# Convolution: last 50 columns by output-channel halves, whole-row transfers, six banks for the inverse, sums ahead of the second bank

**Profile.** One profiled execution on the slowest core, in us unless ns is written; L12 is line 12 of the kernel. 1 busy time (PEld: TensorE's weight loads), 2 busy tenths in 40 slices (PEclk: granted clock), 3 DMA queues, 4 the chain that ended last, 5 costly groups with the idle time before them and its releaser, 6 DMA issues. The chain is left out here.

```text
span 1181.6 us, 29582 instructions
## 1 busy us (share of the span) xinstructions
PE 989.4 (84%) x12310; PEld 703.0 (59%) x12310; DVE 840.4 (71%) x1939; ACT 529.4 (45%) x933; POOL 543.5 (46%) x508
## 2 busy tenths in 40 slices
PE   3588979799897979989798998879889797988956
PEld 0236738476574846657384765738567474856746
DVE  5668595776858678696867878586775968778541
ACT  2245363543636354463635446363543726344341
POOL 3555271734627163372716346271642817254271
PEclk9669999999999999999999999999999999999878
DMA  9929299596997969799896979979597996979093
GB/s 326 338 86 272 83 260 286 147 282 189 298 255 207 290 186 273 216 291 264 224 272 186 280 227 295 243 210 286 160 288 212 269 283 179 285 205 286 2 288 75
DMA packets 396580, 274.76 MB, mean 233 GB/s; under 512 B 130912, under 2 KB 396064, under 8 KB 396192
## 3 DMA queue, kind: packets, MB, share of 16 engines
q1 hardware_dynamic: 394432, 271.92, 83.4%
q0 software_dynamic: 1056, 0.54, 0.3%
q10 hardware_dynamic: 960, 0.41, 0.1%
HBM read 137.02 MB, written 134.75 MB: 230 GB/s over the span
## 5 line engine op out<-in xcount | busy, mean ns | idle before, releaser
L358 PE MATMUL bank<-wconv,gn 128*128 128x192 f16 (+2 forms) x5904 | 425.3, 233 | 6.9 <-DVE gn L794 4.9
L358 PEld LDWEIGHTS bank<-wconv,gn 128*128 128x128 f16 x5904 | 402.8, 100 | 36.9 <-issue 28.8
L826 DVE BATCH_NORM_STATS2 stats<-img 128x6 f32<-128x512 f32 x512 | 309.5, 678 | 26.9 <-DMA img<-in_x_dram 26.9
L713 POOL TENSOR_TENSOR img<-img,half 128x512 f32<-128x512 f32 x192 | 238.9, 1272 | 194.6 <-ACT half L640 193.6
L961 DVE TENSOR_TENSOR img<-bank,img 128x512 f32<-128x512 f32 x320 | 201.3, 683 | 91.0 <-PE bank L493 90.7
L640 ACT ACTIVATE half<-bank 128x512 f32<-128x512 f32 x192 | 107.7, 596 | 186.7 <-PE bank L493 184.9
L780 DVE SCALAR_TENSOR_TENSOR img<-bank,nu,img 128x512 f32<-128x512 f32 x144 | 97.4, 694 | 124.6 <-PE bank L358 122.9
L691 POOL TENSOR_TENSOR gn<-half,gn 128x512 f16<-128x512 f32 x144 | 150.2, 1043 | 75.9 <-ACT gn L570 75.6
L493 PE MATMUL bank<-shared,et 32*128 32x512 f32 x1024 | 148.2, 660 | 42.8 <-DVE img L961 40.8
L395 PE MATMUL bank<-img,cf 128*32 128x512 f32 x1024 | 138.0, 661 | 52.1 <-DMA img<-in_x_dram 34.6
L697 POOL TENSOR_TENSOR erow<-erow,ecol 32x260 f32<-32x260 f32 x16 | 10.9, 680 | 303.1 <-ACT ecol L578 303.1
(11 more groups left out here) (114 smaller groups left out, 800.5 us busy)
## 6 DMA issues: line engine op xcount, KB each, us to landing
img<-in_x_dram SPq DMA_DIRECT2D x72, 1024.0 KB, 11.3
out_dram<-img SPq DMA_DIRECT2D x64, 1024.0 KB, 9.4
out_dram<-img SPq DMA_DIRECT2D x64, 520.0 KB, 6.5
out_dram<-img SPq DMA_DIRECT2D x64, 504.0 KB, 9.1
img<-in_x_dram SPq DMA_DIRECT2D x56, 520.0 KB, 4.9
img<-in_x_dram SPq DMA_DIRECT2D x56, 504.0 KB, 7.2
img<-in_mix_dram SPq DMA_DIRECT2D x2, 1024.0 KB, 6.7
halo<-img POOLq DMA_DIRECT2D x32, 16.5 KB, 4.5
```

What stands on the lines that cost most here:

```text
L358: last = nc.tensor.matmul(conv_ps(u)[:, at:at + (hi - lo) * C], gn[:, gh, j, 2 - a:2 - a + P], wconv[:, wh, a, lo * C:hi * C], start=(j == ...
L713: nc.gpsimd.tensor_tensor(part, part, half[:, copied % 3, :], ALU.add).then_inc(x1_pool, 1)
L826: last = nc.vector.bn_stats(stats[:, c, :], img[k][:, :, c, :])
```

**Timings so far.**

| what | value |
|---|---|
| time, median of 3 runs | 1188.81 us (1185.98 to 1193.03) |
| time of the profiled execution | 1183.38 us |
| its span | 1181.6 us |
| TensorE matmul busy | 989.4 us (84%), 12310 instructions |
| weight load busy (overlaps) | 703.0 us (59%) |
| VectorE busy | 840.4 us (71%) |
| ScalarE, GpSimd busy | 529.4 us (45%), 543.5 us (46%) |
| convolution matmuls (L358) | 5904, busy 425.3 us |
| DMA queue of the images | 394432 packets, 271.92 MB, 83.4% of the 16 engines' span |

**Reference program.**

```python
# x: (16, 32, 256, 256) f32; per sample, in two layers
x = x + L0(_gn(x), w_real, w_imag)   # fft2, 16 x 16 low modes mixed over channels, real part of ifft2
x = x + L1(_gn(x), weight, bias)     # 3 x 3 convolution by FFT of size 512, cropped around the centre, + bias
# _gn: group norm of 16 groups of 2 channels over (2, 256, 256)
# L1: out = sp[:, :, 127:383, 127:383] + bias
# sp is nonzero only up to row and column 257, so the image rows and columns from 0 to 130 alone get a convolution
```

**Modification.** The first five units stay 16 columns x 32 channels. Columns 80 to 129 become two units (32 and 18 columns) for the channels 16 to 31 and two for 0 to 15, again nine units, but 53 pieces in place of 41: the last 16 become 28, whose moving operand has at most 96 columns. The tap weights lie as [tap, channel half, column, 16 channels], and the edge gets its own copy. All image transfers have whole rows; those of the upper row half wait for unit 7 (channels 16 to 31) and unit 9. From the fourth burst on the inverse goes through six banks in turn, and the fourth burst stands ahead of the last nine pieces. The sums of the moments go ahead of unit 1's pieces.

```diff
-        wconv = sb("wconv", [P, 2, K3, 8 * C], f16)
+        wconv = sb("wconv", [P, 2, K3, 2, TAPW, C // 2], f16)
+        wedge = sb("wedge", [P, 2, 2, 2, P], f16)
...
-        PIECES = [(u, j) for u in range(9) for j in range(4 * u, min(4 * u + 5, NBLK))]
-        SLOTS = [0, 5, 10, 5, 5, 16]
+        UNITS = [(None, 16 * u, 16) for u in range(5)] + [(oh, w0, nw) for oh in (1, 0) for w0, nw in ((80, 32), (112, 18))]
+        def blocks(m):
+            oh, w0, nw = UNITS[m]
+            return range(w0 // 4, min((w0 + nw) // 4, NBLK - 1) + 1)
+        PIECES = [(m, j) for m in range(9) for j in blocks(m)]
+        SLOTS = [0, 5, 10, 5, 5, 28]
...
-        SBANK = [(2, 3, 6, 7) if b < 3 else (0, 1, 2, 3) if b % 2 else (6, 7, 4, 5) for b in range(8)]
-        DRAINED = [None, 0, 1, 2, None, 3, 4, 5]
+        SBANK = [(2, 3, 6, 7)] * 3 + [(0, 1, 2, 3), (6, 7, 0, 1), (4, 5, 2, 3), (6, 7, 0, 1), (4, 5, 2, 3)]
+        DRAINED = [None, 0, 1, 2, 3, None, 4, 5]
...
-                for q in QS:
-                    send(q, OUTW, W, right_stored[q])
                 if load:
                     sp.wait_ge(halo_in, 32 * n)
-                    for q in QS:
-                        sp.wait_ge(right_stored[q], 16 * n)
-                        fetch_part(q, OUTW, W)
...
-                sp.wait_ge(conv_added, 9 * n)
-                send(QS[0], 0, OUTW, left_stored[QS[0]])
-                for i, q in enumerate(QS):
-                    if load:
-                        sp.wait_ge(left_stored[q], 16 * n)
-                        fetch_part(q, 0, OUTW)
-                    for to in QS[1:3] if i == 0 else QS[3:4] if i == 1 else ():
-                        send(to, 0, OUTW, left_stored[to])
+                for pair, units in ((QS[0:2], 7), (QS[2:4], 9)):
+                    sp.wait_ge(conv_added, 9 * (n - 1) + units)
+                    for q in pair:
+                        sp.dma_start(outr[n - 1, 0, q], img[1 - k][:, 0, 8 * q:8 * q + 8, :]).then_inc(high_stored[q], 16)
+                    for q in pair:
+                        if load:
+                            sp.wait_ge(high_stored[q], 16 * n)
+                            fetch(n + 1, 1 - k, 0, q)
...
+                chans = C if oh is None else C // 2
+                at, size = (4 * (j - 1 - j0) + lo) * chans, (hi - lo) * chans
...
+                    w = wconv[:, wh, a, :, lo:hi, :].rearrange("p h v o -> p v h o") if oh is None else wconv[:, wh, a, oh, lo:hi, :]
...
-                    pe.wait_ge(s_copied, N_ACT * n + act_done(7))
...
-                    pe.wait_ge(x1_dve, N_DVE * n)
-                    pe.wait_ge(s_copied, N_ACT * n)
+                    pe.wait_ge(s_copied, N_ACT * prev + act_done(7))
...
-                        if i >= 1:
+                        if i == 3:
+                            conv_slot(prev, 2, 0, 5)
+                        elif i >= 1:
                             conv_slot(prev, i - 1)
                 pe.wait_ge(moments_ready, n + 1)
                 nc.tensor.matmul(bank[2][:, 0:P], ones[:, :], moments[:, :, :, :], start=True, stop=True).then_inc(sums_mm, 1)
+                if has_prev:
+                    conv_slot(prev, 2, 5)
...
-                    elif b == 4:
+                    elif b == 5:
                         if has_prev:
                             pe.wait_ge(conv_added, 9 * n)
...
-                conv_run(0, 3)
+                conv_run(0, 5)
                 over_h(0)
-                conv_run(3, 5)
+                conv_run(5, 9)
                 over_h(1)
                 over_w(2)
                 over_w(3)
-                conv_run(5, 7)
+                conv_run(9, 14)
                 over_h(2)
...
-                conv_run(7, 16)
-                for b in range(3, 8):
+                conv_run(14, 19)
+                over_h(3)
+                conv_run(19, 28)
+                for b in range(4, 8):
                     over_h(b)
...
                     .then_inc(moments_ready, 1)
-                conv_add_of(1)
...
                 nc.vector.tensor_scalar(col(sc, VE), col(sc, VAR), 0.0, EPS, ALU.max, ALU.add).then_inc(var_ready, 1)
+                conv_add_of(1)
                 rsqrt(RS, VE, var_ready, dev_ready)
...
                     if b == 1:
                         conv_add_of(5)
+                    elif b == 2:
+                        conv_add_of(6)
                     elif b == 3:
                         advance(9, "variance")
-                        conv_add_of(6)
+                    elif b == 4:
+                        advance(1, "over")
                         conv_add_of(7)
                         conv_add_of(8)
-                        advance(1, "over")
```

More of the change, by code:

```diff
@@ L102, in bass_spectral_then_conv, with wtaps @@
         edge_ps = bank[6][:, 0:2 * NBLK].rearrange("p (i j) -> p i j", i=2)
+        def wtaps(part):
+            return wconv[:, part].rearrange("p a h v o -> p (a h) (v o)")
         NU0, RNU0, NU1, RNU1, ALPHA, BETA, NUV, NUV2, NUM, BIAS_CD = range(10)
@@ L179, in bass_spectral_then_conv @@
         low_stored = [sem(f"low_stored{q}") for q in range(4)]
-        right_stored = [sem(f"right_stored{q}") for q in range(4)]
-        left_stored = [sem(f"left_stored{q}") for q in range(4)]
+        high_stored = [sem(f"high_stored{q}") for q in range(4)]
         act_step = sem("act_step")
@@ L184, in bass_spectral_then_conv @@
         dve_setup = sem("dve_setup")
-        PIECES = [(u, j) for u in range(9) for j in range(4 * u, min(4 * u + 5, NBLK))]
-        SLOTS = [0, 5, 10, 5, 5, 16]
-        assert sum(SLOTS) == len(PIECES) == 41
+        UNITS = [(None, 16 * u, 16) for u in range(5)] + [(oh, w0, nw) for oh in (1, 0) for w0, nw in ((80, 32), (112, 18))]
[4 more added lines that the diff above has]
+        SLOTS = [0, 5, 10, 5, 5, 28]
+        assert sum(SLOTS) == len(PIECES) == 53
         BURSTS = [(a, t) for t in (1, 0) for a in range(4)]
-        SBANK = [(2, 3, 6, 7) if b < 3 else (0, 1, 2, 3) if b % 2 else (6, 7, 4, 5) for b in range(8)]
-        DRAINED = [None, 0, 1, 2, None, 3, 4, 5]
+        SBANK = [(2, 3, 6, 7)] * 3 + [(0, 1, 2, 3), (6, 7, 0, 1), (4, 5, 2, 3), (6, 7, 0, 1), (4, 5, 2, 3)]
+        DRAINED = [None, 0, 1, 2, 3, None, 4, 5]
         DVE_J = [(0, 1, 2) if b % 2 else (0, 1) for b in range(8)]
@@ L212, in conv_ps @@
         def conv_ps(u):
-            return bank[4 + u % 2]
+            return bank[4 + u % 2][:, :]
         CORNER = [(4 * k, min(4 * k + 4, NBLK)) for k in range(9)]
@@ L219, in bass_spectral_then_conv @@
         outr = out.rearrange("b (q c) (t p) w -> b t q p c w", q=4, t=2)
-        FIRST_LOAD, NEXT_LOAD = 32, 48
         LAST = samples - 1
@@ L266, in turn_over @@
             def turn_over(n, k, load):
[L268 to L273, removed]
                 sp.wait_ge(x1_dve, N_DVE * (n - 1) + dve_done(4))
                 sp.wait_ge(x1_pool, N_ACT * (n - 1) + act_done(4))
+                if n == samples:
+                    sp.wait_ge(halo_in, 32 * n)
                 for q in QS:
@@ L282, in turn_over @@
                     sp.dma_start(erow[:, i, :], img[1 - k][i:i + 1, 1, :, 0:OUTW]).then_inc(erow_in, 16)
-                sp.wait_ge(x1_dve, N_DVE * n)
-                sp.wait_ge(x1_pool, N_ACT * n)
-                for q in QS:
-                    send(q, OUTW, W, right_stored[q])
                 if load:
                     sp.wait_ge(halo_in, 32 * n)
-                    for q in QS:
-                        sp.wait_ge(right_stored[q], 16 * n)
-                        fetch_part(q, OUTW, W)
                     sp.wait_ge(packed_first, 2 * n)
@@ L316, in _ @@
                 sp.wait_ge(low_stored[q], 16 * samples)
-                sp.wait_ge(right_stored[q], 16 * samples)
-                sp.wait_ge(left_stored[q], 16 * samples)
+                sp.wait_ge(high_stored[q], 16 * samples)
             sp.wait_ge(edge_stored, 16 * samples)
@@ L339, in conv_edge, with conv_piece @@
                     src = gn[:, gh, j0:NBLK, OUTW - a:OUTW].rearrange("p j r -> p r j")
-                    last = nc.tensor.matmul(edge_ps[:, 0:a, 0:NBLK - j0], wconv[:, wh, a, t * C:t * C + P], src,
+                    last = nc.tensor.matmul(edge_ps[:, 0:a, 0:NBLK - j0], wedge[:, wh, a - 1, t // 4, :], src,
                                             start=(k == 0), stop=(k == len(jobs) - 1), skip_group_check=True)
                 last.then_inc(edge_mm, 1)
-            def conv_piece(n, u, j):
+            def conv_piece(n, m, j):
+                oh, w0, nw = UNITS[m]
+                j0, j1 = blocks(m)[0], blocks(m)[-1]
@@ L346, in conv_piece @@
                 if j == 0:
                     pe.wait_ge(halo_done, n + 1)
-                if j % 4 == 0 and (j == 0 or j > 4 * u):
+                if m < 7 and j % 4 == 0 and (j == 0 or j > j0):
                     pe.wait_ge(g_lo, TURNS * n + j // 4 + 1)
[L350 to L354, removed]
+                if j == j0 and m >= 2:
```

(67 more changed lines are left out.)

**Effect.** The kernel now needs 3.1% less time.

The changed kernel takes 1154.35 us (median, 1150.73 to 1156.7); the kernel before took 1190.92 us beside it. The ratio is 0.969 (95% interval 0.964 to 0.974): 3.1% faster, where 1205 us and a slower kernel were forecast.

The account below looks back on a forecast made before the run. TensorE was taken to set the pace around the change, then VectorE with the last five bursts' evictions and next statistics. 3.2 - 0.8 - 1.0 = +1.4 us in 15 samples, 21 us, less a few for filled gaps: 1205 us, range 1179 to 1228.

Parts of the forecast that it names:

- The price of narrow matmuls: Last convolution pieces on TensorE: 252 narrow matmuls at 51 ns each, 12.9 us after 9.7, so 3.2 us more per sample.
- The loads: Loads the forward transform waited 1.8 us for land earlier with whole rows: 1 us per sample back at most.
- The early sums: Sums ahead of the second bank shorten VectorE's chain to the mixing, where TensorE waited 1.6 us: 0.8 us back per sample.
- The fourth burst and the six banks: Fourth burst ahead of the last nine pieces: three evictions early on VectorE, but 1.1 us earlier on TensorE; nothing net.
- The rival named for the other side: Transfer relief removes all load waits, early sums and six banks hide added matmuls: 1173 us; faster by over 0.5% had 0.25.

**Why the prediction was wrong.**

The kernel went from 1190.92 to 1154.35 us. The main cause, some 22 of these 36 us, is the transfers together with the split: images move in whole rows, and the two channel halves let the first half of that traffic start when the seventh of the nine units of the convolution is added (unit 7). With all of the change but the early sums the kernel took 1168.36 us. VectorE's wait for loads ahead of its statistics fell from 26.9 us before to 2.8 there and to 2.7 in the whole change. Some 6 of the 22 us lie at the end of the kernel, where their cause is not separated from another wait (last point below). The other 12 to 14 us are the sums of the moments put ahead of a piece of the convolution: VectorE's wait for them fell from 36.6 to 12.5 us.

Taking either condition of the transfers away from the whole change brings the waits for loads back: with both halves stored at unit 9 the kernel took 1260.66 us and that wait was 56.6 us, with the same transfers cut into half rows 1449.67 us and 87.7. These losses show that both are needed; they are larger than the gain and do not measure it. Each alone, put into the kernel before, costs time: whole rows alone 1291.47 us, the split alone 1272.2. The parts do not add; in these runs the split pays only as the gate that whole rows need.

Point by point:

- **The price of narrow matmuls: the step that failed.** The forecast took 51 ns for anything narrow, "what a weight load costs", and so 3.2 us more per sample. It came from 18 matmuls in 1.18 us, nine of 192 columns and nine of 64, and charged the time in which a short run drains to the narrow ones: in the trace the 18 start within 0.93 us. The fit to 81 mixed ones in 5.42 us gave 128 and 64 columns one price. From start to start at the full clock, matmuls of 192, 128, 96 and 64 columns stand 83, 56, 42 and 29 ns apart. After the change 81 of mostly 96 columns took 3.34 us, 41 ns each. The cleanest row is in the last sample, where nothing stands between them: 252 narrow ones took 10.01 us after, the 144 before took 9.40. The cost is 0.6 us per sample, not 3.2, as both move the same number of columns (21312). Over 15 samples that is 39 of the 51 us between 1205 and 1154. The next two lines are from the timelines, before and after.

```profile
1160.86 9.40 PE L358 MATMUL bank<-wconv,gn 128*128 128x64 f16 x144
```

```profile
1128.48 10.01 PE L359 MATMUL bank<-wconv,gn 128*128 128x32 f16 x252
```

- **The loads: right in kind, and near in size.** "1 us at most" per sample was allowed. The stretch of the statistics became 1.2 us shorter, a little more than that. What the forecast missed is how near the kernel stood to much longer waits: moving one gate by 7.6 us cost 106 us. It also never asked when the 8.4 MB that now wait for the convolution (4.2 MB before) could start; the answer, unit 7 instead of unit 9, decides between 1154 and 1261 us.
- **The early sums: right.** 0.8 us per sample was forecast. With the sums put back late the kernel took 1168.36 us, 12 to 14 us more than the whole change, 0.8 to 0.9 per sample.
- **The fourth burst and the six banks: right.** "Nothing net" was forecast, and without them the kernel took 1151.74 us.
- **The rival named for the other side** (relief in the transfers outweighs the matmuls, 1173 us) named the right relief, but had the early sums and the six banks hide matmuls at 3.2 us, of which there were 0.6. With 0.6 in their place the forecast's own sum is 0.6 - 0.8 - 1.0 = -1.2 us per sample, about 1173 us from 1190.92. Of the 19 us from there to 1154, some 7 are samples that became 1.7 us shorter instead of 1.2, and 5.6 lie at the end of the kernel.
- **Left out: the end of the kernel.** For the last sample the stores of the lower row half now wait until the halo (two image rows that the convolution needs first, in a small load of their own) has landed. VectorE's wait for it fell from 8.94 to 4.51 us, and the stretch behind the last sums from 94.7 to 89.1 us of the span. That the new wait does this is not shown: the kernels with whole rows alone and with both halves stored at unit 9 have it too, and VectorE waited 6.8 and 7.8 us for the halo there, behind other stores that had started later than in the whole change.

Not tried: the old order of the transfers with all the rest of the change, the early sums alone in the kernel before, and the halo's wait by itself. Not explained: why packets of half a row (504 and 520 bytes) took a mean of 47 and 41 ns with the split alone, where they took 36 and 34 in the kernel before, with the same transfers.

**What to carry to other kernels.**

Price a matmul from a long run of its own width, from start to start, or from its columns at the granted clock; in the mean of a run of 18 the drain weighs heavily. Where a buffer is stored and reloaded inside a loop, work out when its last writer lets the first transfer go and how long all that waits behind it takes, before pricing any engine's work. A part of a change can be harmful alone and necessary in company, so test what the whole loses without it, and not only what it gains by itself.

**What the runs showed of the hardware.**

- Matmuls of 96 columns in float16, each with its own 128 x 128 weights, start 42 ns apart at a granted clock of 1.0; of 192 columns 83 ns, 128 columns 56, 64 columns 29, 32 columns 25. So down to 64 columns the time goes by the columns, and the weight loads add little that shows. The Trainium skill, "TensorE: Matmul & The Clock Gate", section "Back-to-back issue gap", gives about 81 ns for 128 columns in a sustained stream of load and matmul pairs; this case's 56 ns for 128 columns lie far below that, and the measurement decides.
- Packets of half a row have no fixed price. On the mean one of 1024 bytes took 49 ns on its DMA engine in the kernel before, with the split alone and with half rows in the whole change. One of 504 bytes took 36, 47 and 47 ns in these three, one of 520 bytes 34, 41 and 56. The Trainium skill, "DMA: Bandwidth & Descriptors", section "Specifications", sets the least size for full rate at 512 bytes, with a read-modify-write below it. The traces show no step there: 504 and 520 bytes stand at 36 and 34 ns in the kernel before, and with half rows in the whole change those of 520 bytes, above that size, took longer. Their 520 KB stores landed in 12.7 us, where they took 6.5 in the kernel before.
- TensorE's granted clock fell behind its waits for loads. With the split alone it stood idle for 4.5 us from 608.7 us, and from 611.5 to 618.3 us the clock was 1.2 GHz. In the stage with these waits the granted clock was 0.87 with the split alone and 0.73 with half rows in the whole change (599 to 636 us), where it was 1.00 before. The forward transform's 1024 matmuls took 787 ns each with both pairs at unit 9, 669 in the whole change. So a wait for loads also slows what stands behind it.
